# One core, a four-block transformer step: the state space layer's recurrence split between VectorE and GpSimd, and its matrix parts and two loads moved

## What was changed

GpSimd runs the recurrence for the last 8 of the 32 channel groups, VectorE for the other 24, and VectorE waits for GpSimd ahead of the fourth piece of the coefficients. TensorE does local parts 0 to 3 between the states, one behind every second of them. The loads of matrices 6 and 7 are asked for as soon as local parts 0 and 1 are done, ahead of those of 4 and 5, and the last four local parts are done in the order 6, 7, 4, 5.

```diff
--- before.py
+++ after.py
@@ -2389,6 +2389,22 @@
         yl = [x.rearrange("p (g l) -> p g l", g=GI) for x in (q.rearrange("p k g a b -> p (k g a b)"), y_odd)]
 
         i_step, r_step = sem("i_step"), sem("r_step4")
+        pool_scanned, SCANNED = sem("pool_scanned"), 1 + 3 * (TPB - 1)
+        PIECE = NG // 4
+
+        def scan(e, link, gs):
+
+            link(e.memset(h_all[:, 0, gs], 0.0))
+            for t in range(1, TPB):
+                hp = h_all[:, t - 1, gs].rearrange("p g a b -> p g (a b)")
+                for k, a in enumerate((DR_, DI_)):
+                    cb = cols[:, a, gs].rearrange("p (g o) -> p g o", o=1).to_broadcast([P, gs.stop - gs.start, 2 * NB])
+                    ins = e.tensor_tensor(q[:, k, gs].rearrange("p g a b -> p g (a b)"), hp, cb, ALU.mult)
+                link(ins)
+                link(e.tensor_tensor(q[:, 0, gs], q[:, 0, gs], s_all[:, t - 1, gs], ALU.add))
+                e.tensor_tensor(h_all[:, t, gs, 0, :], q[:, 0, gs, 0, :], q[:, 1, gs, 1, :], ALU.subtract)
+                link(e.tensor_tensor(h_all[:, t, gs, 1, :], q[:, 0, gs, 1, :], q[:, 1, gs, 0, :], ALU.add))
+
         pool_normed = sem("pool_normed")
         TURNED = [0, 7, 9, 12, 2 * NI]
         tr_done, hT_done, u_ps, u_out = (sem("str_done"), sem("shT_done"), sem("u_ps"), sem("u_out"))
@@ -2408,11 +2424,11 @@
 
                 for n in range(4):
                     matrix_in(n)
+                for n in (6, 7):
+                    sp.wait_ge(t_ps, n - 5)
+                    matrix_in(n)
                 sp.wait_ge(s_ps, NI)
                 for n in (4, 5):
-                    matrix_in(n)
-                for n in (6, 7):
-                    sp.wait_ge(t_ps, n - 5)
                     matrix_in(n)
                 for n in range(NI):
                     sp.wait_ge(y_out, n + 1)
@@ -2472,20 +2488,12 @@
                 dve.wait_ge(s_out, NI)
 
                 link = Chain(dve, r_step)
-                link(v.memset(h_all[:, 0], 0.0))
-                for t in range(1, TPB):
-                    hp = h_all[:, t - 1].rearrange("p g a b -> p g (a b)")
-                    for k, a in enumerate((DR_, DI_)):
-                        cb = cols[:, a, :].rearrange("p (g o) -> p g o", o=1).to_broadcast([P, NG, 2 * NB])
-                        ins = v.tensor_tensor(q[:, k].rearrange("p g a b -> p g (a b)"), hp, cb, ALU.mult)
-                    link(ins)
-                    link(v.tensor_tensor(q[:, 0], q[:, 0], s_all[:, t - 1], ALU.add))
-                    v.tensor_tensor(h_all[:, t, :, 0, :], q[:, 0, :, 0, :], q[:, 1, :, 1, :], ALU.subtract)
-                    link(v.tensor_tensor(h_all[:, t, :, 1, :], q[:, 0, :, 1, :], q[:, 1, :, 0, :], ALU.add))
-
-
-                PIECE = NG // 4
+                scan(nc.vector, link, slice(0, NG - PIECE))
+
+
                 for k in range(4):
+                    if k == 3:
+                        dve.wait_ge(pool_scanned, SCANNED)
                     gs = slice(k * PIECE, (k + 1) * PIECE)
                     hr, hi = (h_all[:, :, gs, a, :].rearrange("p t g b -> p g b t") for a in range(2))
                     cb = lambda a: cols[:, a, gs].rearrange("p (g o u) -> p g o u", o=1, u=1).to_broadcast([P, PIECE, NB, TPB])
@@ -2514,6 +2522,8 @@
                     for t in range(b * TPB + 4, (b + 1) * TPB):
                         ins = nc.gpsimd.tensor_scalar(h[:, t, :], w.x[:, t, :], w.rstd[:, t:t + 1], shift[:, t:t + 1], ALU.mult, ALU.add)
                     ins.then_inc(pool_normed, 1)
+                pool.wait_ge(s_out, NI)
+                scan(nc.gpsimd, Chain(pool, pool_scanned), slice(NG - PIECE, NG))
 
             @block.scalar
             def _(act):
@@ -2567,6 +2577,7 @@
                     transposed(2 * b + 1)
                 inputs_out(2 * NB - 2)
                 inputs_out(2 * NB - 1)
+                act.wait_ge(pool_scanned, SCANNED)
                 for n in range(NI):
                     gelu(n)
 
@@ -2646,10 +2657,10 @@
                 pe.wait_ge(turn_out, 2 * NI)
                 for n in range(NI):
                     states(n)
-                for n in range(4):
-                    local_part(n)
+                    if n % 2 == 1:
+                        local_part(n // 2)
                 pe.wait_ge(s_out, NI)
-                for n in range(4, NI):
+                for n in (6, 7, 4, 5):
                     local_part(n)
                 for n in range(NI):
                     state_part(n)
```

## The computation

```python
def _L1_attn_ref(x, in_W, in_b, log_dt, C, log_A_real, A_imag, D_skip, glu_W, glu_b, out_W, out_b):
    B, L, D, N = (8, 128, 128, 32)
    x_in = x @ in_W.T + in_b
    u = jnp.swapaxes(x_in, 1, 2)
    ...
    K = jnp.exp(dtA[:, :, None] * jnp.arange(Lseq, dtype=jnp.float32))
    Ceff = Cc * (jnp.exp(dtA) - 1.0) / A
    k = 2.0 * jnp.einsum('hn,hnl->hl', Ceff, K).real
    ...
    y = jnp.fft.irfft(u_f * k_f, n=n)[..., :Lseq]
    y = y + u * D_skip[:, None]
    y = jax.nn.gelu(y, approximate=False)
    ...
```

## Where the time went without the edit

| | us |
|---|---|
| median of 3 runs (lowest, highest) | 1150.38 (1148.58, 1153.87) |
| the profiled execution, its own time | 1154.5 |
| its span | 1153.0 |
| TensorE busy in the span (83%) | 956.2 |
| VectorE busy (71%) | 819.7 |
| ScalarE busy (61%) | 698.9 |
| GpSimd busy (40%) | 456.7 |

### Its profile

The page is one execution under the profiler, slowest core; times in us unless marked ns, Lnnn a source line. Parts: engine busy times, 40 slices in busy tenths (PEclk is TensorE's granted clock), DMA queues, the critical chain, the costliest instruction groups (busy, mean ns, idle before and its releaser), DMA issues. The chain is left out here.

```text
span 1153.0 us, 26859 instructions
## 1 busy us (share of the span) xinstructions
PE 956.2 (83%) x9021; PEld 623.5 (54%) x9021; DVE 819.7 (71%) x2061; ACT 698.9 (61%) x1463; POOL 456.7 (40%) x526
## 2 busy tenths in 40 slices
PE   4575699999999999997788997875767767999993
PEld 2242233333443443433555777874655556999991
DVE  6888889999999999865875445646595775544444
ACT  4595277777888777774464566764602455666660
POOL 5807221233221122221377536762200174776441
PEclk9886599999999999999588999996968855999997
DMA  8235202111111100000221213649056142342216
GB/s 215 68 118 181 94 31 73 39 39 46 51 50 43 39 30 29 2 2 24 72 70 57 70 45 94 195 118 292 2 152 187 42 127 51 86 103 79 63 55 225
DMA packets 102430, 96.90 MB, mean 84 GB/s; under 512 B 15181, under 2 KB 85672, under 8 KB 102296
## 3 DMA queue, kind: packets, MB, share of 16 engines
q1 hardware_dynamic: 88120, 75.16, 22.9%
q0 software_dynamic: 8640, 17.84, 4.6%
q10 hardware_dynamic: 5536, 2.18, 0.7%
HBM read 60.05 MB, written 34.82 MB: 82 GB/s over the span
## 5 line engine op out<-in xcount | busy, mean ns | idle before, releaser
L569 DVE TENSOR_REDUCE part<-sps 128x2 f32<-128x1024 f32 (+2 forms) x307 | 327.5, 1114 | 27.1 <-PE sps L557 15.1
L912 ACT ACTIVATE prob<-tpa 128x1024 f32<-128x1024 f32 (+1 forms) x208 | 192.8, 927 | 45.2 <-PE tpa L858 43.3
L744 POOL TENSOR_SCALAR_AFFINE_SELECT prob<-prob 128x512 f32<-128x512 f32 x128 | 80.2, 638 | 307.0 <-ACT prob L912 307.0
L1743 POOL DMA_INDIRECT yk<-yo,place x142 | 145.3, 1023 | 111.7 <-ACT yo L1772 90.7
L1248 POOL DMA_INDIRECT xg<-pair,slot x128 | 127.1, 993 | 93.6 <-DVE slot L1399 55.4
L878 PE MATMUL ops<-prob,vs 128*32 128x512 f32 (+3 forms) x1536 | 157.8, 498 | 0.1
L912 ACT ACTIVATE prob<-tpb 128x512 f32<-128x512 f32 (+1 forms) x224 | 126.8, 566 | 35.6 <-PE tpb L858 35.5
L550 PE MATMUL sps<-qk 48*128 48x512 bf16 (+2 forms) x734 | 132.5, 338 | 12.8 <-DVE part L569 7.8
L1800 DVE COPY place<-xt 128x1 uint32<-128x1 uint32 x142 | 21.7, 153 | 128.5 <-ACT esg L1766 79.3
L1863 PE MATMUL banks<-xT,y 128*128 128x128 f32 x852 | 108.8, 278 | 2.5 <-DVE y L1794 2.3
L1863 PEld LDWEIGHTS banks<-xT,y 128*128 128x128 f32 x852 | 102.7, 195 | 3.7 <-issue 3.7
(11 more groups left out here) (365 smaller groups left out, 1871.2 us busy)
## 6 DMA issues: line engine op xcount, KB each, us to landing
xt<-xg SPq DMA_DIRECT2D x142, 65.0 KB
qk<-term SPq DMA_DIRECT2D x24, 256.0 KB, 2.7
qk<-qk SPq DMA_DIRECT2D x64, 96.0 KB
arena<-kpad SPq DMA_DIRECT2D x6, 1024.0 KB, 11.9
powers<-powr SPq DMA_DIRECT2D x8, 516.0 KB, 5.4
pair<-powers SPq DMA_DIRECT2D x8, 516.0 KB
qk<-qk SPq DMA_DIRECT2D x64, 64.0 KB
pair<-yk SPq DMA_DIRECT2D x8, 512.0 KB, 7.2
```

The costliest lines, as they stand in the source:

```text
L569: return nc.vector.tensor_reduce(to, src, AX.X, ALU.max, negate=True)
L744: nc.gpsimd.affine_select(out=blk, in_=blk, pattern=[[0, HQ], [1, P]], compare_op=ALU.is_ge, fill=0.0, base=0, channel_multiplier=-1).then ...
L912: nc.scalar.activation(prob[:, at:at + len(units), 0:n], slot_of(t, m)[:, :, 0:n], ACT.Exp, scale=float(HD) ** -0.5).then_inc(exp_done, 1)
L1743: nc.gpsimd.indirect_dma_start(out=d.yk, out_offset=bass.IndirectOffsetOnAxis(ap=place[:, u:u + 1], axis=0), in_=yo[u][:], in_offset=None) ...
```

## On the chip

The edit hardly moved the run time (+0.49%).

The changed kernel takes 1154.78 us (median of 14 runs, 1153.16 to 1158.89), the kernel before 1149.19 us (14 runs, 1146.46 to 1153.87). The ratio is 1.0049, 95% interval [1.0036, 1.0062]: slower by about 5.6 us. The profiled execution of the changed kernel took 1155.7 us, its span is 1154.2 us.

The account below looks back on a forecast made before the run. Bounds: instruction blocks about 3.7 us apart and the last matrix's late landing. Recurrence starting 2.7 us later but 1.9 us shorter ends 0.8 us later; removing the matrix wait nets 1.3 us gained: 1149.5 us, range 1145.5 to 1154.5 us.

Parts of the forecast that it names:

- Instructions arrive in blocks of 128 pairs of weight load and matmul, about 3.7 us apart, whatever the blocks do: TensorE's stream of states: 1.47 us of work behind 1.99 us of waiting, read as instruction blocks about 3.7 us apart.
- The last states end 2.7 us later, because 96 more pairs stand before them: TensorE's states: 96 more pairs of local parts, three quarters of a 3.7 us block, start the recurrence 2.7 us later.
- The two early loads are free: Loads of matrices 6 and 7 run during the states; the forecast's sum gave them no cost.
- the strongest way to the other side: Two loads delay instruction blocks and GpSimd slows VectorE, some 3 us each way, about 1155 us; slower by over 0.5%: 0.08.
- The last matrix no longer holds up the state parts: Ahead of TensorE's state parts: matrix wait gone, first coefficient piece at about 858.2 us, 1.3 us ahead of their old start.
- The recurrence loses 1.9 us by narrowing from 32 to 24 channel groups: VectorE's recurrence at three quarters width: each step loses near 0.27 us, 1.9 us over seven.
- The operation times: VectorE's recurrence: an operation takes 0.42 us on 256 elements, 0.28 us on 128, so about 0.35 us on 192.
- GpSimd needs about 16 us and is done before the fourth piece: GpSimd's share of the recurrence: 35 operations and their waits take about 16 us, done well before the fourth coefficient piece.
- The 0.39 us for an operation: GpSimd's share of the recurrence: each small operation takes about 0.39 us.

## Review

### Why the prediction was wrong

The prediction was 1149.5 us with a range up to 1154.5 us, a gain of about 1 us on the 1150.38 us then known of the kernel before. The kernel took 1154.78 us, 5.6 us more than before (ratio 1.0049 [1.0036, 1.0062]). The main cause is the early loading of two matrices: while their 2 MB come in, the blocks of instructions that TensorE's states are waiting for come late. With the loads put back in their old place, the last local parts in the order of the loads and all else as changed, the ratio was 1.0018 [0.9999, 1.0036]; with the recurrence whole on VectorE, the loads alone made the step from 1.0019 [1.0002, 1.0037] to 1.0057 [1.0039, 1.0076]. That is 3.6 and 4.4 us. The rest, about 2.2 us (interval 0.2 to 4.3), is what the kernel took more with only TensorE's order changed. The step of the prediction that failed is that its sum put the two early loads at nothing.

Point by point:

- **Instructions arrive in blocks of 128 pairs of weight load and matmul, about 3.7 us apart, whatever the blocks do. Right, without the loads.** With TensorE's new order alone the blocks began 3.45 to 4.01 us apart, and the first of them 4.24 us behind the first state matmul. DMA queues between 828 and 840 us in the kernel before, when no data moved, show what arrives (packets, MB, share of 16 engines):

```profile
q8 instruction: 4, 0.07, 2.4%
```

  Four packets in 12 us (over the whole span of either kernel it is 76 packets with 1.25 MB, 16.4 KB each). The Trainium skill, on the page "Runtime: NRT & Kernel Launch", section "Instruction fetch mechanics", says that an engine's instructions are refilled in blocks of 16 KiB, 256 instructions, with which the size of these packets and the 128 pairs agree. It calls the cost of crossing a block mostly hidden; here the measurement decides: 1.99 us of idle time stood ahead of a block of 1.47 us, since the pairs of the states are short.

- **The last states end 2.7 us later, because 96 more pairs stand before them. Right for this part**: with the order alone they ended 3.55 us later (16.40 us against 12.85), with the split added 2.75 us (15.60 us).

- **The two early loads are free. Wrong; this is the step that failed.** Only as the strongest way to the other side, outside its sum, did the prediction have them delay the blocks. In the changed kernel two blocks came 5.92 and 5.10 us behind the ones before them, each behind a load, and all four kernels with early loads have a distance of 5.6 to 5.9 us behind the first request, none of the four without. The last states ended 7.18 us later in place of 2.7. The same window in the changed kernel, where a load fills the queues until about 831.3 us:

```profile
q1 hardware_dynamic: 3690, 1.88, 57.1%
q8 instruction: 2, 0.03, 1.1%
```

  Two instruction packets came in these 12 us, where it was four before and three with TensorE's order changed and the loads late. The trace shows when they come. The packets that carry the two late blocks run at 831.0 and 840.2 us, just as the two loads' data end (831.2 and 840.3 us); the blocks begin 2.6 and 2.5 us behind their packets, the others in the two kernels 2.4 to 2.9 us. DMA queues from 831.0 to 831.1 us:

```profile
q8 instruction: 1, 0.02, 70.0%
q1 hardware_dynamic: 21, 0.01, 32.7%
```

  In the three other kernels with early loads both late packets come at the end of a load's data too, but for a few last rows of it. Whether they wait in the DMA engines or at the memory was not tried.

- **The last matrix no longer holds up the state parts. Right, but given back in large part.** From the first coefficient operation to the first state part it took 2.92 us in place of 5.02. But TensorE now idles 4.92 us right before. In all eight traces the state parts begin at a granted clock of 0.50, and in this one it lasts 5.6 us into them, in place of 2.7 (76 matmuls in the first 4 us, 104 before). With the recurrence whole and no table load in the way the state parts to the last gelu still took 17.40 us with early loads (clock at 0.50 for 5.4 us) and 15.70 us without (2.1 us): 1.7 of the 2.1 us were lost there. That the clock is what they were lost to fits the sizes, since 3.3 us more at half the speed are worth about 1.65 us. That the idle time is what keeps it low is argued only: the three traces with 4.92 to 5.24 us of it have 5.4 to 5.6 us at 0.50 and the other five 2.1 to 4.0, but the 4.0 us (with the recurrence split and nothing else changed) stand behind no idle time at all.

- **The recurrence loses 1.9 us by narrowing from 32 to 24 channel groups. Wrong: 0.24 us.** The operation times were right: with GpSimd's recurrence left out a step took 1.52 us and the whole 10.87 us, 1.9 us less than before. With GpSimd working on the other quarter a step took 1.78 us, as on the full width. The prediction named this as a danger and left it out of the sum. Its strongest way to the other side, loads that delay the blocks and a GpSimd that slows VectorE, came to about 1155 us, close to the 1154.78 measured, partly by luck: against its "some 3 us each way" the loads cost 3.6 to 4.4 us and GpSimd 1.7 us of the recurrence's gain, and the clock and the table load are not in it. The Trainium skill, page "SBUF — State Buffer", section "Who interferes with whom", says that a VectorE instruction with two SBUF inputs and a GpSimd instruction that reads SBUF block each other in full, by order of issue; all five operations of a step are of this kind. The lockstep of the two engines at 1.78 us a step agrees with it.

- **GpSimd needs about 16 us and is done before the fourth piece. Right in what mattered**: it took 13.1 us, seven steps in VectorE's rhythm of 1.78 us, and nothing lost time by waiting for it to end. The 0.39 us for an operation was too high: by line they took 0.25 to 0.38 us in the mean.

- **Left out: where ScalarE's new wait puts the table load.** The load of gelu's table (1.28 us) moved from idle time to right before the first gelu. With TensorE waiting for GpSimd instead, the state parts to the last gelu took 16.99 us in place of 18.65; the time of the kernel moved from 1.0049 to 1.0041 [1.0023, 1.0058], which is not clear of the intervals.

Summed over the stretch: +7.18 (states), -0.24 (recurrence), -2.10 (matrix wait), +2.59 (the state parts to the last gelu, with clock and table load) make +7.43 us in the two traces; the timed runs say 5.6 us. In the six experiments the stretch was longer than before by 1.7 to 6.1 us and the timed ratios make 2.1 to 6.5 us; a trace is a single execution, and the two agree within 2 us in each kernel.

### What to carry to other kernels

Where TensorE's pairs are short and its idle time has no releaser at regular distances, count instructions and not busy time: work moved into such gaps is not free, since it takes places in the blocks, and a bulk load moved there slows the blocks themselves. A wait taken away ahead of TensorE's next long piece can give back less than its length: here the engine stood idle ahead of the piece instead, and the low clock lasted longer into it. Before a recurrence is shared between VectorE and GpSimd, look at the form of its operations: with two SBUF inputs on both sides the narrower part was as slow as the whole.

### What the hardware showed that was not expected

- TensorE's blocks of 128 pairs began 3.45 to 4.01 us apart with quiet queues, and 5.6 to 5.9 us apart behind the request of a 1 MB load of short rows (2,048 of 512 bytes); the packet with the late block's instructions came as the load's data ended.
- VectorE and GpSimd, each with a dependent chain of five operations per step on two SBUF inputs, fell into one rhythm of 1.78 us, for 192 and 64 elements; VectorE alone took 1.52 us.
- The state parts began at 0.50 of the full clock in every trace. It lasted 5.4 to 5.6 us with 4.92 to 5.24 us of idle time right ahead, 2.8 us with 3.17 us, and 2.1 to 4.0 us with none.
- A wait of ScalarE placed ahead of its next function moved that function's table load behind the next wait too: counted from the first state matmul it ran 41 us later than before (864.94 against 823.72 us, before 826.79 against 826.87).
